# A four-layer graph and expert network in one kernel: the warming matmuls behind the first experts are dropped

## The edit

Eight of the twelve counts in the table become zero. G0, F0a, F0b and F0c stay. Each entry's count is of matmuls; with cwT used twice, 69 matmuls (138 instructions) go. Nothing else changes: the waits on both sides of each call stay as they are.

```diff
-        WARM = {'F2d': 11, 'F0c': 8, 'F0a': 2, 'F0b': 4, 'G0': 8, 'G1a': 13, 'cwT': 5, 'G2a': 12, 'G2b': 8, 'F2a': 6, 'F2b': 7, 'G3': 2}
+        WARM = {'F2d': 0, 'F0c': 8, 'F0a': 2, 'F0b': 4, 'G0': 8, 'G1a': 0, 'cwT': 0, 'G2a': 0, 'G2b': 0, 'F2a': 0, 'F2b': 0, 'G3': 0}
```

## The computation

```python
for layer in range(4):
    x = x + graph_step[layer](layernorm(x))
    x = x + experts[layer](layernorm(x))
# L0: dense diffusion, then 8 experts 512->1024->512, top 2
# L1: segment sum @ weight + bias, then 8 experts 512->64->512, top 2, gelu
# L2: 10 steps of a similarity-weighted graph iteration, then one of 16 experts,
#     picked from the mean of x over the nodes: W_sel = We[argmax(...)]
# L3: [x, mean of neighbours] @ W.T + b, then 8 experts 512->64->512, top 2, relu
```

## Where the time went without the edit

| | before |
|---|---|
| median of 3 runs | 349.3 us (349.0 to 349.43) |
| profiled execution, its own time | 351.16 us |
| its span in the trace | 349.2 us |
| granted TensorE clock, mean | 0.994 |
| PE busy | 321.2 us (92%) |
| VectorE busy | 207.7 us (59%) |
| warming matmul instructions, all | 182, of which 138 from 215.9 us on |

### Its profile

The page is one execution under the profiler, slowest core; times in us unless marked ns, Lnnn a source line. Parts: engine busy times, 40 slices in busy tenths (PEclk is TensorE's granted clock), DMA queues, the critical chain, the costliest instruction groups (busy, mean ns, idle before and its releaser), DMA issues. The chain is left out here.

```text
span 349.2 us, 5481 instructions
## 1 busy us (share of the span) xinstructions
PE 321.2 (92%) x1884; PEld 252.9 (72%) x1885; DVE 207.7 (59%) x561; ACT 117.6 (34%) x258; POOL 21.6 (6%) x55
## 2 busy tenths in 40 slices
PE   6897769999899999998999999899998998899996
PEld 6544668799789998988759887559577686464971
DVE  5986579578767868771038785855358451523521
ACT  1100455557355746561234560024024112010310
POOL 2500120000000000000000001010010010100000
PEclk9999998999999999999999999999999999999999
DMA  6897950039393939570019545400000004000001
GB/s 203 324 387 211 339 216 0 0 111 372 112 372 124 363 124 361 206 274 0 0 9 377 163 179 113 129 2 2 0 1 0 2 0 125 27 0 0 2 0 61
DMA packets 28679, 46.20 MB, mean 132 GB/s; under 512 B 11662, under 2 KB 12244, under 8 KB 28652
## 3 DMA queue, kind: packets, MB, share of 16 engines
q1 hardware_dynamic: 28652, 45.83, 38.0%
HBM read 45.30 MB, written 0.52 MB: 131 GB/s over the span
## 5 line engine op out<-in xcount | busy, mean ns | idle before, releaser
L1239 PEld LDWEIGHTS PS<-wide,ring 128*128 128x128 f32 x512 | 58.2, 192 | 3.1 <-issue 2.6
L1239 PE MATMUL PS<-wide,ring 128*128 128x128 f32 x512 | 58.6, 275 | 2.0 <-issue 1.2
L617 DVE TENSOR_TENSOR w_lo<-ring,w_hi 128x512 fp32r<-128x512 f32 x64 | 41.9, 689 | 6.7 <-ACT w_hi L947 6.7
L947 ACT ACTIVATE w_hi<-ring 128x512 fp32r<-128x512 f32 x64 | 37.8, 625 | 14.3 <-issue 7.5
L871 ACT ACTIVATE xnT<-PS 128x512 f32<-128x512 f32 x14 | 8.4, 597 | 70.4 <-PE PS L1061 70.4
L606 DVE SCALAR_TENSOR_TENSOR X<-PS,cw,X 128x512 f32<-128x512 f32 x18 | 12.7, 747 | 28.1 <-PE PS L1340 20.3
L955 ACT ACTIVATE wide<-PS,bias_cols 128x128 f32<-128x128 f32 x64 | 18.3, 369 | 26.4 <-PE PS L1239 26.3
L1116 PE MATMUL PS<-ones 128*128 128x128 f32 x182 | 25.3, 297 | 2.1 <-POOL ident L334 2.1
L1116 PEld LDWEIGHTS PS<-ones 128*128 128x128 f32 x182 | 24.2, 211 | 2.8 <-POOL ident L334 1.7
L1310 PE MATMUL PS<-w_hi,hid_hi 128*128 128x512 f32 x64 | 25.0, 391 | 0.0
L1312 PE MATMUL PS<-w_lo,hid_hi 128*128 128x512 f32 x64 | 25.0, 391 | 0.0
(11 more groups left out here) (287 smaller groups left out, 540.6 us busy)
## 6 DMA issues: line engine op xcount, KB each, us to landing
ring<-in_L_ffn_we_dram SPq DMA_DIRECT2D x16, 2048.0 KB, 12.6
ring<-in_L_gnn_W_dram SPq DMA_DIRECT2D x1, 2048.0 KB, 9.2
w<-in_L_gnn_W_dram SPq DMA_DIRECT2D x1, 1024.0 KB, 7.1
w_raw<-in_L_ffn_W_dram SPq DMA_DIRECT2D x1, 1024.0 KB, 19.6
w1g<-in_L_gnn_weight_dram SPq DMA_DIRECT2D x1, 1024.0 KB, 12.8
w<-in_L_ffn_W_dram SPq DMA_DIRECT2D x4, 256.0 KB, 4.6
ring<-in_L_ffn_W_dram SPq DMA_DIRECT2D x4, 256.0 KB, 4.4
ring<-in_L_ffn_W_dram SPq DMA_DIRECT2D x1, 1024.0 KB, 7.4
```

What stands on the lines that cost most here:

```text
L617: v.tensor_tensor(w2_lo[:, k % PIECES, :], we2_ring[u][:, k, :], w2_hi[:, k % PIECES, :].bitcast(F32), ALU.subtract).then_inc(sig("F0_w2_l ...
L947: a.activation(w2_hi[:, k % PIECES, :], we2_ring[u][:, k, :], ACT.Copy).then_inc(sig("F0_w2_hi"), 1)
L1239: ins = mm(PS[:, HID0 + k // 4, (k % 4) * P:(k % 4 + 1) * P], we1_ring[u][:, c, k * P:(k + 1) * P], tokens[:, c, :], start=c == 0, stop=c ...
```

## Timing with the edit

New time over old: 1.0369, so slower.

The median is 362.81 us in 4 runs (360.89 to 363.34), beside 349.37 us before. The ratio is 1.0369, with a 95% interval from 1.0323 to 1.0414. The kernel became 13.4 us slower. The mean granted clock of the profiled execution fell from 0.994 to 0.943.

A forecast was written before the change was run, and what follows sets the result against it. From 216 to 346 us a chain of small stages alternating between TensorE and other engines was taken to bound the kernel. Clock loss 4 x 1.15 = 4.6 us, less 0.6, is +4.0: 353.4 us, range 350.6 to 357.5.

The forecast's parts named there:

- the gain: Two small expert stages: warming matmuls overrun the weights' copy, so dropping them gives back about 0.3 us each, 0.6 in all.
- four falls at 1.0 to 1.3 us each: Of the new idle times from 216 to 302 us, four drop the clock: 4 x 1.15 = 4.6 us lost.
- idle times that the prediction had listed: New TensorE waits: 4.3 us at 216, 2.7 at 254, 2.4 at 264, two of 1.6 at 281-286, 3.2 at 291, 1.2 at 302.
- The discount for overlap: Each low stretch costs 1.0 to 1.3 us, less than 1.7, as part meets other engines' work or DMA waits.
- A wait of 0.8 us: Waits of 0.8 us between dense stretches leave the clock up now; the expert stages were counted only as 0.6 us gained.
- The strongest way to the other side: Single waits under 4.5 us between dense stretches leave the clock up; only the 0.6 us remain, 348.7 us; no separate chance given.

The follow-up runs named there:

- the last experiments: Against the kernel before: only the 11 matmuls ahead of the picked expert's matmuls dropped (351.2 us); all eight counts at about half (357.65, 350.3, 356.66, 356.75 us).

## Looking back

### Why the prediction was wrong

**What was right.** The prediction said that nearly all of the dropped matmuls filled waits and that only those of the two small expert stages overran, by 0.3 us each. The trace after shows gains of 0.28 and 0.30 us. (The waits that it gave as 2.84 and 2.62 us are the lengths of the warming matmuls in them; without these the gaps measured 2.71 and 1.49 us.) It said that the loss would be the clock's and that the kernel would be slower. It is: five stretches at 1.2 GHz cost 13.6 us by the shift of the instructions around them, the gain gives 0.6 us back, and the sum of 13.0 us stands beside a measured +13.4 us (349.37 to 362.81 us). Between the low stretches the shift does not grow, so the other idle gaps cost nothing.

**The step that failed: four falls at 1.0 to 1.3 us each.** This term was put at 4.6 us and measured 13.6 us, 2.7 us for each of five falls. It took every low stretch to be like the only one of the kernel before, about 3.4 us long with dense work behind it, so 4 x 3.4 = 13.6 us at half clock. The changed kernel was at half clock for 6.8 + 3.4 + 3.4 + 17.1 + 6.8 = 37.5 us. The low time is the mis-sized part. The number of falls was nearly right, and four of the five came at idle times that the prediction had listed, or right behind them. (Its sum, 349.3 + 4.0, is 353.3 us and not 353.4.)

In the longest stretch, in the stage of the picked expert, TensorE was busy 14.75 of 18 us, but in pieces: mean sums of one column, a wait of 0.74 us, transposes, a wait of 1.49 us for a DMA. The clock rose only 6 us into the gapless matmuls of the picked expert. With only the three counts of this stage dropped, there was likewise one stretch, of 10.2 us, and the kernel took 352.64 us, 0.93% more. There the clock rose earlier, behind 3.67 us of transposes and in front of that expert's matmuls. With only the last of the three dropped, the cost was 0.27%. So waits that follow one another close by can share one long low stretch; what sets its length in a given execution stays open. Behind the same wait of 4.3 us it was 6.8 us in the changed kernel and 3.4 us where the matmuls of that wait alone were dropped.

**The discount for overlap was about right, by an average.** The prediction took 1.15 of the 1.7 us that 3.4 us at half clock can cost, or 68%, because part of it meets other engines' work. The 37.5 us can cost 18.8 us and cost 13.6, or 73%. But the share was not the same everywhere. The two short stretches cost 1.55 and 1.65 of 1.7 us, the first one 2.93 of 3.4 us, and the last one 3.32 of 3.4 us, since TensorE's matmuls are the path there. Only the longest came cheap, 4.18 of 8.5 us. In it the transposes took 1.7 us longer, and the wait for the DMA behind them, 3.15 us before (filled by warming matmuls, 291.15 to 294.30), shrank to 1.49 us.

**A wait of 0.8 us was taken as harmless.** The expert stages were counted as a pure gain of 0.6 us, since waits of 0.8 us elsewhere left the clock up. The fifth fall came there: in the last expert stage of the changed kernel TensorE was busy 3.23 of the 4 us in front of the fall, and the stretch behind it cost 3.3 us. With the 5 warming matmuls of the two expert stages dropped alone, the kernel took 354.47 us, 1.46% more, the dearest of the groups dropped alone, for a wait of 0.77 us. The neighbours of the wait are matmuls on 8 partitions, which stand as busy in the trace. They may be the reason, but no run tests that at this place, and in the first of the two stages of the changed kernel the clock stayed at 1.00 behind the same wait.

**The cause, tested.** The kernel got slower because its remaining matmuls ran at half clock, and the clock fell because full-size work was missing in the waits. All 69 matmuls kept in number and place, but working on 8 of 128 partitions, gave 364.94 us, no better than dropping them (362.81). The clock fell to 0.51 behind 4.40 us in which TensorE was busy throughout. So it was not the idle gaps, waking up or an empty queue. Whether it is the rows read, the weights loaded or the products formed that counts, the runs do not separate. The Trainium skill, "TensorE: Matmul & The Clock Gate", section "What's actually happening", puts it as "the default state is throttled, and activity releases the throttle". The trace agrees with the second half: the low stretches of the changed kernel end 3.1 to 7.3 us into work without a wait. For the first half there is a hint. The first 16 instructions of warming matmuls in the kernel before took 3.78 us, where 16 of them took 1.95 us at 263.76, though the clock column reads 1.00 at both.

**The strongest way to the other side** was that single waits under 4.5 us leave the clock up, for 348.7 us. It fell: the one wait of 4.3 us, with its 13 matmuls dropped alone, cost 0.65% (351.89 us).

Dropped alone, the 13 matmuls in front of the first aggregation, the three groups in the stage of the picked expert and that of the two small expert stages cost 0.65 + 0.93 + 1.46 = 3.04%, of 3.69% together. The two groups of the similarity iteration (G2) and that of the last graph step (G3) were not tried alone. The two low stretches in G2 cost 3.2 us in the trace, or 0.9%. With them the sum is over the 3.69%, so the prices don't add up exactly; the falls of an execution with one group dropped are not all found in the one with all dropped.

### What to carry to other kernels

Here a warming matmul in a wait cost nothing as long as the wait was longer than it, and leaving it out could cost more than the wait itself (3.3 us for a wait of 0.77 us). Price it by the matmuls that follow, at half clock, and don't stop at the shortest low stretch of the trace: the ones here lasted 3.4 to 17.1 us. Don't read the risk from PE's busy share. Look for several short waits in a row, and for matmuls on few partitions or few columns next to a wait, where several of these falls came. Size each filler to end just as the wait does; a gain of 0.3 us from trimming one is small beside the 3.3 us of one fall.

### What was not expected of the hardware

- Matmuls on 8 partitions take the same time as full ones (3.16 us for 26 instructions, 3.06 us for the full ones), stand as busy, and still the clock fell behind them.
- The same wait gave low stretches of different length. Behind 4.3 us of idle time it was 6.8 us in one kernel and 3.4 us in another, where the clock fell 0.6 us closer to the start of the work (0.3 us ahead of it and not 0.9).
- The kernel before isn't free of this either. Its runs beside the last experiments lay between 348.76 us at a mean clock of 1.000 and 356.02 us at 0.976, with 350.2 us at 0.995 and 352.06 us at 0.988 between them. In two experiments (the expert stages' count dropped, and the last count of F2 dropped) the clock fell at 288 us, right behind the matmuls of 1 and 16 columns that pick the expert, although the warming matmuls ahead of it were in place. By the shift neither of these falls cost anything.
- The low stretch at 51 us came in five of the eight profiled executions, in code that all kernels share. These five reached the first aggregation at 219.4 to 220.3 us, the three without it at 218.3 to 218.7 us, so about 1 us between two executions can stem from there alone.
